# A deformable convolution: three hat buffers, and another order in an image's first step

## The edit

There are three buffers of `near` and `rowh` instead of two. The hats of slices 0, 1 and 2 of the next image are made in steps 6, 7 and 8 (slice 0 in step 7, slices 1 and 2 in step 8 before, slice 2 there behind the weights); the hats of slice t + 3 in steps 0 to 4 (slice t + 2 in steps 1 to 5 before). In step 0 of an image (`first`) TensorE turns the nine weight banks ahead of the offset convolution, the turned x and the turned maps, and ScalarE copies in the new order. `bound` and `weights` keep their places on VectorE.

```diff
-        base, near = sb("base", [128, 144, WIN]), [sb(f"near{i}", [128, 144, WIN]) for i in range(2)]
-        rowh = [sb(f"rowh{i}", [128, 72, WIN]) for i in range(2)]
+        base, near = sb("base", [128, 144, WIN]), [sb(f"near{i}", [128, 144, WIN]) for i in range(3)]
+        rowh = [sb(f"rowh{i}", [128, 72, WIN]) for i in range(3)]
...
+        def bank_of_x(b, t):
+
+            return banks_before(b, t) + (TAPS if t == 0 and not (isinstance(b, int) and b < 0) else 0)
...
@@ scalar, step
-                if prep and t < NCH:
+                first = main and t == 0
+                if prep and t < NCH and not first:
                     maps_bias(b + 1, t)
...
+                    x_turned(b + 1, t, n, at)
                     n, at = n + 1, at + 1
...
+                if prep and first:
+                    maps_bias(b + 1, 0)
+                    x_turned(b + 1, 0, n + TAPS, at + TAPS)
+                    maps_sorted(b + 1, 0)
...
@@ vector, hats
-                d = near[c % 2]
-                if c > 0:
-                    dve.wait_ge(s_out[2], PRIME + TILES * n + c)
+                d = near[c % 3]
+                if c >= 3:
+                    dve.wait_ge(s_out[2], PRIME + TILES * n + c - 1)
+                elif not (isinstance(n, int) and n == 0):
+                    dve.wait_ge(s_out[2], PRIME + TILES * n - (1 if c == 0 else 0))
...
@@ vector, step
-                if main and 1 <= t <= 5:
-                    hats(b, t + 2)
-                if prep and main and t >= 7 or not main and t in (2, 8):
-                    hats(b + 1, 1 if t == 8 else 0)
+                if main and t <= 4:
+                    hats(b, t + 3)
+                if main and prep and t >= 6:
+                    hats(b + 1, t - 6)
+                if not main and t in (2, 4, 8):
+                    hats(0, {2: 0, 4: 1, 8: 2}[t])
                 if ahead and t == NCH:
                     variance(b + 2)
                 if prep and t < NCH:
...
-                if prep and t == NCH:
-                    hats(b + 1, 2)
                 if main and t >= 1:
...
@@ tensor, sample
-                pe.wait_ge(s_ev, PRIME + banks_before(b, t, prep))
+                pe.wait_ge(s_ev, PRIME + banks_before(b, t, prep) - (1 if prep and t == 1 else 0))
...
@@ tensor, step
-                if prep and t < NCH:
+                first = main and t == 0
+                if prep and t < NCH and not first:
                     maps(b + 1, t)
...
-                if prep and t < NCH:
+                if prep and t < NCH and not first:
                     turn_x(b + 1, t, bank, i)
...
-                if prep and t < NCH:
+                if prep and t < NCH and not first:
                     turn_maps(b + 1, t)
...
+                if prep and first:
+                    maps(b + 1, 0)
+                    turn_x(b + 1, 0, bank, i)
+                    turn_maps(b + 1, 0)
```

More of the change, by code:

```diff
@@ L188, in store_turned @@
             def store_turned(n, c):
-                sp.wait_ge(s_ev, PRIME + banks_before(n - 1, c) + 1)
+                sp.wait_ge(s_ev, PRIME + bank_of_x(n - 1, c) + 1)
                 sp.sem_inc(s_pass_sp, 1)
@@ L247, in step @@
                     if t > 0:
-                        pool.wait_ge(s_turn, PRIME + banks_before(b, t - 1) + 1)
+                        pool.wait_ge(s_turn, PRIME + bank_of_x(b, t - 1) + 1)
                     elif main:
@@ L295, in step @@
                     normalize(b + 1, 2 * t + 3)
-                if prep and t < NCH:
+                first = main and t == 0
+                if prep and t < NCH and not first:
                     maps_bias(b + 1, t)
-                    act.wait_ge(s_turn, PRIME + n + 1)
-                    act.wait_ge(s_xs, PRIME + 16 * (NCH * (b + 1) + t))
-                    act.activation(stage[:], turn_ps[at % 2][:].rearrange("p (a c) -> p a c", c=C), ACT.Identity).then_inc(s_ev, 1)
+                    x_turned(b + 1, t, n, at)
                     n, at = n + 1, at + 1
@@ L307, in step @@
                     for i, k in enumerate(taps_turned(t)):
-                        if prep and t < NCH and i == 1:
+                        if prep and t < NCH and i == 1 and not first:
                             maps_sorted(b + 1, t)
@@ L314, in step, with x_turned @@
                     maps_sorted(b + 1, t)
+                if prep and first:
+                    maps_bias(b + 1, 0)
+                    x_turned(b + 1, 0, n + TAPS, at + TAPS)
+                    maps_sorted(b + 1, 0)
                 if ahead and t == NCH:
                     first_rows(b + 2)
+            def x_turned(n, c, bank, at):
+                act.wait_ge(s_turn, PRIME + bank + 1)
+                act.wait_ge(s_xs, PRIME + 16 * (NCH * n + c))
+                act.activation(stage[:], turn_ps[at % 2][:].rearrange("p (a c) -> p a c", c=C), ACT.Identity).then_inc(s_ev, 1)
             def first_rows(n):
@@ L390, in hats @@
                 dve.wait_ge(s_sig, at + 1)
-                dve.scalar_tensor_tensor(rowh[c % 2][:], d[:, 0:72, :], 2.0, maps[:, 144:216, None].to_broadcast([128, 72, WIN]),
+                dve.scalar_tensor_tensor(rowh[c % 3][:], d[:, 0:72, :], 2.0, maps[:, 144:216, None].to_broadcast([128, 72, WIN]),
                                          ALU.mult, ALU.mult).then_inc(s_hat, 1)
@@ L396, in product @@
                 n, at = UNITS * (j1 - j0), 24 * ky + UNITS * a0
-                rows, cols = rowh[c % 2][:, at:at + n, :], near[c % 2][:, 72 + at:72 + at + n, :]
+                rows, cols = rowh[c % 3][:, at:at + n, :], near[c % 3][:, 72 + at:72 + at + n, :]
                 dst = outer[:, ky, j0:j1, :, h, :].rearrange("p j u (r c) -> p (j u) r c", c=WIN)
@@ L409, in weights @@
                 else:
-                    dve.wait_ge(s_turn, PRIME + banks_before(n, i - 2, prep) + (1 if prep else 0) + 3 * ky + 3)
+                    dve.wait_ge(s_turn, PRIME + banks_before(n, i - 2, prep) + (1 if prep and i > 2 else 0) + 3 * ky + 3)
                 if i < NCH:
```

## The program it belongs to

```python
def _L0_conv_ref(x, offset_w, offset_b, weight):      # DG = 2, 3x3 taps, dilation 2
    om = _grouped_conv(x, offset_w, offset_b, DG)     # offset convolution: offsets and masks
    off = om[:, :DG * 2 * KK].reshape(B, DG, KK, 2, Ho, Wo)
    mask = sigmoid(om[:, DG * 2 * KK:]).reshape(B, DG, KK, Ho, Wo) * 2.0
    py = off[:, :, :, 0] + grid_y                     # tap position + offset
    px = off[:, :, :, 1] + grid_x
    val = _bilinear_gather(x, py, px) * mask[:, :, None]
    return einsum('bgckhw,ogck->bohw', val, weight)
...
x = x + _L0_conv_ref(_gn(x), L0_conv_offset_w, L0_conv_offset_b, L0_conv_weight)
x = x + _L1_conv_ref(_gn(x), w1_real, w1_imag, w2_real, w2_imag)   # rfft2, two corners mixed, irfft2
```

## Baseline

| | |
|---|---|
| median of 3 runs | 2597.01 us (2594.7 to 2597.29) |
| profiled execution | 2595.87 us, span 2594.1 us |
| TensorE busy over the span | 2138.6 us (82%) |
| VectorE busy | 1343.0 us (52%) |
| ScalarE busy | 837.4 us (32%) |
| deformable part | from the start to about 1540 us |

### Its profile

One profiled execution on the slowest core, in us unless ns is written; L12 is line 12 of the kernel. 1 busy time (PEld: TensorE's weight loads), 2 busy tenths in 40 slices (PEclk: granted clock), 3 DMA queues, 4 the chain that ended last, 5 costly groups with the idle time before them and its releaser, 6 DMA issues. The chain is left out here.

```text
span 2594.1 us, 67631 instructions
## 1 busy us (share of the span) xinstructions
PE 2138.6 (82%) x27397; PEld 1714.0 (66%) x27397; DVE 1343.0 (52%) x1954; ACT 837.4 (32%) x1572; POOL 108.1 (4%) x90
## 2 busy tenths in 40 slices
PE   5899999999999999999999979975455545555698
PEld 4677677677777777776777759974444444444598
DVE  3665765675675665666657817862222222222255
ACT  2444544544444544544444424430000000000243
POOL 3000100000000000000000000000000000000000
PEclk9899999999999999999999989997867787777899
DMA  3343343332333433333323322219999999999686
GB/s 126 83 119 79 90 119 83 95 106 75 111 86 83 116 85 91 111 78 82 78 79 95 99 92 109 94 65 413 428 422 427 425 423 422 425 423 426 271 339 276
DMA packets 100154, 495.95 MB, mean 191 GB/s; under 512 B 14592, under 2 KB 48768, under 8 KB 69632
## 3 DMA queue, kind: packets, MB, share of 16 engines
q1 hardware_dynamic: 90624, 459.55, 49.5%
q10 hardware_dynamic: 8192, 16.79, 1.7%
q0 software_dynamic: 1152, 16.78, 1.6%
HBM read 425.69 MB, written 67.37 MB: 190 GB/s over the span
## 5 line engine op out<-in xcount | busy, mean ns | idle before, releaser
L1140 PE MATMUL m_ps<-wt,xs 128*16 128x128 f32 x8192 | 360.4, 359 | 322.4 <-DMA wt<-wspec 322.4
L1140 PEld LDWEIGHTS m_ps<-wt,xs 128*16 128x16 f32 x8192 | 300.6, 128 | 382.0 <-issue 339.9
L399 DVE TENSOR_TENSOR outer<-rowh,near 128x768 f32<-128x768 f32 (+1 forms) x448 | 355.6, 843 | 107.1 <-PE turn_ps L540 102.4
L311 ACT ACTIVATE samp<-turn_ps 128x512 f32<-128x512 f32 x624 | 343.6, 596 | 146.3 <-PE turn_ps L540 145.0
L499 PE MATMUL v_ps<-samp,patch 64*64 64x144 f32 x9248 | 348.7, 290 | 50.5 <-DVE val L368 26.2
L499 PEld LDWEIGHTS v_ps<-samp,patch 64*64 64x64 f32 x9248 | 295.9, 136 | 107.6 <-issue 106.0
L1122 DVE COPY ys<-m_ps 128x512 f32<-128x512 f32 x128 | 88.5, 692 | 531.0 <-PE m_ps L1140 531.0
L274 ACT ACTIVATE val<-v_ps 128x432 f32<-128x432 f32 (+2 forms) x432 | 212.6, 499 | 437.0 <-PE v_ps L499 433.5
L540 PEld LDWEIGHTS turn_ps<-ident,outer 128*128 128x128 f32 x2496 | 286.6, 142 | 91.6 <-issue 49.1
L540 PE MATMUL turn_ps<-ident,outer 128*128 128x128 f32 x2496 | 335.9, 275 | 6.6 <-ACT samp L311 5.3
L1209 ACT ACTIVATE rows<-z_ps 128x512 f32<-128x512 f32 x64 | 68.3, 1067 | 767.9 <-PE z_ps L1267 767.3
(11 more groups left out here) (91 smaller groups left out, 1837.7 us busy)
## 6 DMA issues: line engine op xcount, KB each, us to landing
wt<-wspec SPq DMA_DIRECT2D x128, 2048.0 KB, 12.5
patch<-xn_scratch SPq DMA_DIRECT2D x272, 256.0 KB, 4.5
band<-x SPq DMA_DIRECT2D x64, 256.0 KB, 2.7
xn_scratch<-stage SPq DMA_DIRECT2D x64, 256.0 KB, 2.8
x_scratch<-band SPq DMA_DIRECT2D x64, 256.0 KB, 4.7
xin<-x_scratch SPq DMA_DIRECT2D x8, 2048.0 KB, 7.9
y_scratch<-ys ACTq DMA_DIRECT2D x256, 64.0 KB, 6.9
yin<-y_scratch SPq DMA_DIRECT2D x8, 2048.0 KB, 12.0
```

Of the source, the lines that this page charges most:

```text
L311: act.activation(samp[:, :, 4 * k:4 * k + 4, 2 * (k % 3):2 * (k % 3) + W], turn_ps[(at + i) % 2][:].rearrange("p (g r c) -> p g r c", g=DG ...
L399: return dve.tensor_tensor(dst, rows[:, :, :, None].to_broadcast([128, n, WIN, WIN]), cols[:, :, None, :].to_broadcast([128, n, WIN, WIN]) ...
L1140: ins = pe.matmul(ps[2 * i + f][32 * j:32 * j + 2 * B, (q % 4) * C:(q % 4 + 1) * C], xs[i][:, y, (1 - r) * B:(3 - r) * B], wt[i][:, r, y, ...
```

## On the chip

Slower: a run takes 1.0% more time than it did.

The changed kernel takes 2621.99 us, the median of 4 runs (2618.94 to 2623.85); the kernel before took 2595.86 us (2593.89 to 2597.29) beside it. The ratio is 1.010, 95% interval 1.0083 to 1.0118. The change makes the kernel slower by 26 us. The profiled execution took 2622.14 us, its span is 2620.4 us.

The account below looks back on a forecast made before the run. VectorE's `bound`, waiting for the later maps, was to hold up TensorE's next sampling: 5.4 + 1.8 + 0.6 - 4.3 = 3.5 us lost an image, about 24 over seven, less 2 for the first: 2618 us, range 2604 to 2631.

Parts of the forecast that it names:

- The gain from the hats: First sampling of an image: without VectorE's late hats of slice 2, about 5.1 us instead of 9.4, 4.3 us won.
- The rest of the first step: TensorE from the first sampling's end to the next sampling: 11.65 us before, estimated 12.3 after the change.
- The rival: Turning ahead shortens the first step's rest by 2 us, new stand without slower matmuls: about 2592 us; faster 0.07, within 0.2% 0.08.
- The new stand: Second sampling: TensorE idle 5.4 us with both buffers full, waiting for VectorE's copies, then matmuls 1.5 to 2 us slower.

## Looking back

### Why the prediction was right

The prediction was 2618 us, in a range from 2604 to 2631, slower with a chance of 0.85; 2622 us was measured. Places in time below are of one image in the middle of the trace, if nothing else is said.

**The main cause.** VectorE's program has `bound`, the largest offset of the next image's slice, ahead of the weights. `bound` waits for the sorted maps of the next image. The new order puts those maps at the end of an image's first step, so VectorE stands idle for about 8.0 us in each of seven images (12.2 us with the old places of the hats). The weights, which nothing else holds up, come late, and behind them the copies of the next sampling. TensorE fills its two PSUM buffers and stands 5.0 to 5.1 us in each of the seven. With `bound` alone moved behind the weights, in the changed kernel, the time fell from 2622.0 to 2576.8 us, and the second sampling ran in 5.04 us without a stand: this one place costs 45 us, more than the whole loss.

**The gain from the hats: right in kind, too large in size.** The prediction put 4.3 us on each of seven images, for the stand of 3.11 us in the first sampling and the slow matmuls behind it, and 2 us more on the first image: 32 us. The first sampling did fall to 5.04 us. With the hats' new places alone the kernel took 2572.3 us, a gain of 25 us. In its trace the stretch of the first two samplings is 27.1 us shorter over the seven images, and the part behind the deformable one 4.9 us longer, for a reason that is not shown. The image that the prediction read has 88 matmuls in 4.60 us behind the stand, and it gained 4.1 us. Two other images of the kernel before have 3.25 us there, one of them behind a stand of 2.19 us only, and they gained 2.1 and 3.0 us.

**The rest of the first step: right in size, by another reason.** Turning the weight banks first was estimated to lengthen the way from the first sampling to the second from 11.65 to 12.3 us, since the turn of the maps would end the step and wait for the bias. After the change the first sampling ends at 853.60 us and the second begins at 865.90: 12.30 us. But the turn of the maps began 0.06 us behind the matmuls before it. TensorE waited for ScalarE during the turning of the banks, 1.39 us near its beginning, which the prediction had also named, and three times 0.20 us: 2.0 us, against 1.66 us in the whole of that way before. That is about half of the 0.65 us; the other half is not accounted for, and that the estimate came out to the tenth is luck. The rival, a step 2 us shorter and a new stand without slower matmuls, did not come. So the turning ahead by itself buys nothing here: the changed kernel with `bound` out of the way took 2576.8 us (ratio to before 0.9887 to 0.9937), the kernel with the hats alone 2572.3 us (0.9882 to 0.992), and the intervals overlap.

**The new stand: right.** `bound` was put at 12.8 us behind the first sampling's end, the end of the weights at 18.7, the stand at 5.4 us and the slower matmuls at 1.5 to 2 us. Measured: 12.78 (866.38), 18.36 (871.96), 5.03, and 2.3 us (88 matmuls in 5.56 us, against 3.25 at full clock). Over the seven images these 88 matmuls took 4.67 to 5.56 us, on average 1.9 us more than at full clock.

**The clock.** Behind the 5.03 us stand the granted clock was 0.50 from 873 to 878 us, the level of 1.2 GHz; over the 88 matmuls behind each of the seven stands it was between 0.50 and 0.68. With `bound` moved it was 1.00 in the same sampling, from 839 to 844. The Trainium skill, "TensorE: Matmul & The Clock Gate", section "HAM oscillation — how this bites in real kernels", says that a wait between two bursts of matmuls can put the clock back, so that each burst starts slow. The trace agrees for these seven stands; behind the shorter ones of the kernel before it is so only in some images.

**The sum.** For an image 3.5 us lost were forecast, and 2 us less for the first. From the first sampling's start to the second one's end 1.5 us were measured in the first image and 3.3 to 4.8 us in the six others, 24.0 us together (in one of them 26.29 us before, 29.62 us after). Over the whole kernel the forecast had two terms: 54.6 us for the new order (seven times 5.4 + 1.8 + 0.6) less 32 us for the hats (seven times 4.3, and 2 more for the first image). Each timed alone, they measured 50.8 and 25.1 us. So the hats' term was 7 us too large and the order's 4 us, and the loss came out at 26 us instead of 22. As one term is taken from the other, the two errors cancel in part: that the time came within 4 us of the forecast is partly luck. The 4.3 us of the hats is the mis-sized term: it was read from one image that had the slow matmuls; the seven together, with the longer stand of the first, gained 27.1 us in the place where 32 were forecast. Of the order's term the stand was put 0.4 us too long in each image.

The Trainium skill, "Perfetto Trace Analysis", section "Optimization Strategy", says that a gap which repeats on the engine that should be full can mean too little SBUF or PSUM for the next tile. Here the gap repeated in seven images, at the point where both PSUM buffers were full, and yet it went without another buffer: moving one reduction of 0.30 us on VectorE removed it. Whether a third PSUM buffer would have done so too was not tried.

### What to carry to other kernels

When work is moved later on one engine, look in every other engine's program for what waits for it, and then for what stands behind that wait: an instruction of 0.30 us that nobody is waiting for yet can hold up all the rest of its engine. Move the waiting instruction behind the ready ones together with its producer. Time the two halves of a change alone: here a gain of 25 us was hidden under a loss of 51.

### What the runs showed of the hardware

Stands of nearly the same length did not cost the same. Two images of the kernel before, both after some 3.1 us without a matmul (TensorE's timeline):

```profile
464.61 3.25 PE L499 MATMUL v_ps<-samp,patch 64*64 64x144 f32 x88 [3.14 <-DVE val L368]
...
650.89 4.70 PE L499 MATMUL v_ps<-samp,patch 64*64 64x144 f32 x88 [3.06 <-DVE val L368]
```

The shorter stand was followed by the slower matmuls: 1.45 us between them for the same 88. The granted clock over the two (the last three numbers are the clock, the DMA share and GB/s):

```profile
464.60:467.80 3.20, 3.10 (x90) 2.66 (x90) 1.97 (x4) 1.44 (x3) 0.00 (x0) 1.00 0.34 115
650.90:655.50 4.60, 4.58 (x88) 4.17 (x88) 2.15 (x4) 1.59 (x3) 0.00 (x0) 0.65 0.35 118
```

With the new order and the old places of the hats, even a stand of 2.21 us was followed by the slower matmuls, at a granted clock of 0.63 (TensorE's timeline):

```profile
1059.90 4.60 PE L511 MATMUL v_ps<-samp,patch 64*64 64x144 f32 x88 [2.21 <-DVE val L380]
```

So one image is a poor sample for what a stand of this length costs; the busy time of all of the sampling (348.7 us with the old stands, 343.2 us with the hats alone) gives the average. What decides whether the clock falls behind such a stand was not tried.
